# One core of a chained graph network: setup stages placed beside dense work, deeper attention buffers, and a late scaling moved to GpSimd

### What is the reference?

```python
x = layernorm(x + gat(x))        # 3 layers: h = x @ W; softmax over the edges of a row (and a loop); sum; elu
x = layernorm(x + sage(x))       # [x, mean of x[src]] @ W.T + b
x = layernorm(x + relational(x)) # relu(sum of (x @ W_kind)[src] + x @ W_self + bias)
x = layernorm(x + attention(x))  # 8 heads over the edges that end in a row, then @ Wo.T + bo
```

### Which lines change?

Four things change together.

1. The edge setup, the run masks and the counts become stages like the others, with dense groups beside them; they use the PSUM banks that edge stages use.
2. From group 50 on the last scaling of a dense group (rows times their inverse deviation) is issued on GpSimd instead of VectorE, and the store waits for that.
3. The attention pass has three buffers instead of two for all that it keeps in SBUF (its two output banks stay two), and a norm's wait for its previous use stands ahead of its statistics instead of its shift.
4. The whole order table is new. TensorE's dense steps (13 make a group) in each stage, as groups:

| stage | before | after |
|---|---|---|
| edge setup, masks, counts | 0 | 3.5 |
| first rows | 40.6 | 40.8 |
| GAT 1: softmax, sums | 5.4, 34.0 | 4.5, 25.4 |
| list of positions | 0.2 | 0.3 |
| gather of scores for GAT 2 | 7.0 | 23.5 |
| GAT 2: softmax, sums | 5.7, 25.8 | 3.4, 19.7 |
| gather of scores for GAT 3 | 15.5 | 23.9 |
| GAT 3: softmax, sums | 5.7, 21.8 | 3.7, 16.5 |
| SAGE, relational | 21.1, 13.2 | 20.2, 10.7 |
| attention | 0 | 0 |

GpSimd's order in the first of the two gather stages (a capital is the four gathers of a chunk, a small letter a dense step):

```diff
     {
-        "gpsimd":
-            "ABCDEFGHIJKLMNOPQRSTABCDEFGHIJKLMaNObPQRcSTdABeCDEfFGgHI",
+        "gpsimd":
+            "AmBpCnDqoEFGprHqsIJKtrLaMsNbOtPQacRdSbTAeBcfCDdEEegFGfhHiIJgjKLhMiNkOjlPmQRkSnTlAmBoCDnpqEFoGrHI",
     },
```

The code:

```diff
...
+POOL_SCALES_FROM = 50
...
         skip = self.repeated if b == self.full else 0
-        sp.wait_ge(self.outed[0], self.outed.at(0, b))
+        if b < POOL_SCALES_FROM:
+            sp.wait_ge(self.outed[0], self.outed.at(0, b))
+        else:
+            sp.wait_ge(self.pool_outed[0], self.pool_outed.at(0, b - POOL_SCALES_FROM))
         sp.dma_start(self.rows(self.out, b)[skip:P, :], self.XT[skip:P, k, :]).then_inc(self.stored[k], 16)
...
         self.nc.gpsimd.tensor_tensor(self.XT[:, k, :], self.XT[:, k, :], self.E[:, k, :], ALU.add).then_inc(self.joined[0], 1)
+        if b >= POOL_SCALES_FROM:
+            yield
+            self.scale_rows(pool, b, self.pool_outed)
+
+    def scale_rows(self, engine, b, done):
+
+        k = b % LANES
+        engine.wait_ge(self.rooted[3], self.rooted.at(3, b))
+        engine.tensor_tensor(tiles_of(self.XT[:, k, :]), tiles_of(self.XT[:, k, :]),
+                             self.root[:, k, 3, :].unsqueeze(2).broadcast_to([P, T, D]), ALU.mult).then_inc(done[0], 1)
 
     def vector_reduce(self, dve, b, n, which):
         k = b % LANES
@@ -842,10 +893,9 @@
         last.then_inc(self.shifted[0], 1)
         yield
         self.vector_reduce(dve, b, 2, 3)
-        yield
-        dve.wait_ge(self.rooted[3], self.rooted.at(3, b))
-        nc.vector.tensor_tensor(tiles_of(self.XT[:, k, :]), tiles_of(self.XT[:, k, :]),
-                                self.root[:, k, 3, :].unsqueeze(2).broadcast_to([P, T, D]), ALU.mult).then_inc(self.outed[0], 1)
+        if b < POOL_SCALES_FROM:
+            yield
+            self.scale_rows(dve, b, self.outed)
 
...
-def edge_setup(nc, a, w, e, ps, sig, sb):
...
+    spread = ps[:, EDGE[0]:EDGE[2], :].rearrange("p b (f n) -> p (b f) n", n=ROWS // 2)
+    assert NTP <= ROWS // 2
...
-    with nc.Block() as block:
-        @block.gpsimd
-        def _(pool):
-            nc.gpsimd.memset(fill[:, :], -1).then_inc(padded[0], 1)
-            nc.gpsimd.memset(idx[:, :, 0, :], 0)
-            nc.gpsimd.memset(idx[:, :, 1, :], e.n_nodes)
-            nc.gpsimd.memset(idx[:, :, 2, :], e.n_nodes + 1)
-            nc.gpsimd.memset(idx[:, :, 3, :], 0).then_inc(padded[0], 1)
-            nc.gpsimd.iota(w.slot_i[:, :], pattern=[[P, NT]], base=0, channel_multiplier=1).then_inc(numbered[0], 1)
-            pool.wait_ge(numbered[0], numbered.at(0, 0))
...
+    def gpsimd(pool, _):
+        yield
+        nc.gpsimd.memset(fill[:, :], -1).then_inc(padded[0], 1)
+        nc.gpsimd.memset(idx[:, :, 0, :], 0)
+        nc.gpsimd.memset(idx[:, :, 1, :], e.n_nodes)
+        nc.gpsimd.memset(idx[:, :, 2, :], e.n_nodes + 1)
+        nc.gpsimd.memset(idx[:, :, 3, :], 0).then_inc(padded[0], 1)
+        nc.gpsimd.iota(w.slot_i[:, :], pattern=[[P, NT]], base=0, channel_multiplier=1).then_inc(numbered[0], 1)
+        yield
+        pool.wait_ge(numbered[0], numbered.at(0, 0))
+
...
+    def vector(dve, _):
+        yield
+        nc.vector.memset(none[:, :], 0.0)
+        nc.vector.memset(before[:, :, :], 0.0).then_inc(cleared[0], 1)
+        yield
+        dve.wait_ge(loaded[0], loaded.at(0, 0, len(srcs) - 1))
+        nc.vector.tensor_copy(idx_f[:, :, :, :], idx[:, :, :, :]).then_inc(converted[0], 1)
+        yield
+        dve.wait_ge(converted[0], converted.at(0, 0))
+        nc.vector.tensor_tensor(tied[:, :, :], idx_f[:, :, 1, :], idx_f[:, :, 2, :], ALU.is_equal)
+        nc.vector.tensor_tensor(tied_f[:, :, :], idx_f[:, :, 1, :], idx_f[:, :, 2, :], ALU.is_equal)
+        nc.vector.tensor_copy(kind[:, :, :], idx_f[:, :, 3, :]).then_inc(compared[0], 1)
+        yield
+        dve.wait_ge(turned[0], turned.at(0, 0, 0))
+        for f in range(3):
+            last = nc.vector.tensor_copy(col[:, f, :], spread[:, f, 0:NTP])
+        last.then_inc(columned[0], 1)
...
+    run_lines(nc, beside, 1, sync=sync, vector=vector, tensor=tensor)
     sig.end(1)
...
     def stats_of(self, dve, c, s, rows):
+        if c:
+            dve.wait_ge(self.normed[0], self.normed.at(0, c - 1, s))
         for j in range(T):
             last = self.nc.vector.bn_stats(self.stats[:, s, j, :], rows[:, j, :])
         last.then_inc(self.tallied[0], 1)
@@ -1398,8 +1473,6 @@
 
     def shift_of(self, dve, c, s, mask=None):
         dve.wait_ge(self.powered[0], self.powered.at(0, c, s))
-        if c:
-            dve.wait_ge(self.normed[0], self.normed.at(0, c - 1, s))
...
+DEEP = 3
...
-    Y, R = take(2, T, D), take(4, T, D)
-    F, Q, G, K, X, V, S, Z, N0, O = (take(2, ROWS) for _ in range(10))
-    link = sb("att_link", [P, 2, ROWS], BF16)
-    gathered, link_in, rows_in, rows_out = sig.gather(AHEAD, per=T), sig.dma(2), sig.dma(2), sig.gather(4, per=T)
+    Y, R = take(DEEP, T, D), take(4, T, D)
+    F, Q, G, K, X, V, S, Z, N0, O = (take(DEEP, ROWS) for _ in range(10))
+    link = sb("att_link", [P, DEEP, ROWS], BF16)
+    gathered, link_in, rows_in, rows_out = sig.gather(AHEAD, per=T), sig.dma(DEEP), sig.dma(DEEP), sig.gather(4, per=T)
...
-        c, i, u = chunk(q), q % 2, q // 2
+        c, i, u = chunk(q), q % DEEP, q // DEEP
         yield
         if u:
-            sp.wait_ge(flipped[0], flipped.at(0, q - 2))
+            sp.wait_ge(flipped[0], flipped.at(0, q - DEEP))
         sp.dma_start(Y[:, i], chunk_rows(w.y_table[2], e, c, 1)).then_inc(rows_in[i], 16)
         if u:
-            sp.wait_ge(summed[0], summed.at(0, q - 2))
+            sp.wait_ge(summed[0], summed.at(0, q - DEEP))
         sp.dma_start(link[:, i, :], dram_ap(w.link_dram, c * ROWS + 1, [[0, P], [1, ROWS]])).then_inc(link_in[i], 16)
...
-        bank = ps[:, OUT + i, :]
-        if u:
+        bank = ps[:, OUT + q % 2, :]
+        if q >= 2:
             pe.wait_ge(norm.normed[0], norm.normed.at(0, q - 2))
...
                              ).then_inc(queried[0], 1)
         yield
         act.wait_ge(clipped[0], clipped.at(0, q))
         if u:
-            act.wait_ge(counted[0], counted.at(0, q - 2))
+            act.wait_ge(counted[0], counted.at(0, q - DEEP))
         nc.scalar.activation(X[:, i, :], X[:, i, :], ACT.Exp).then_inc(exped[0], 1)
...
@@ -2437,16 +2520,16 @@
     edge_tables(nc, w, e, sb)
     with ExitStack() as tmp:
         dense_weights(nc, a, w, ps, sig, sig.buffers(tmp))
-    with ExitStack() as tmp:
-        edge_setup(nc, a, w, e, ps, sig, sig.buffers(tmp))
-    with ExitStack() as tmp:
-        run_masks(nc, w, e, ps, sig, sig.buffers(tmp))
-    with ExitStack() as tmp:
-        segment_counts(nc, w, e, ps, sig, sig.buffers(tmp))
     line = DenseLine(nc, a, w, ps, sig, sb, out)
     w.scattered, w.found = sig.gather(1, per=e.tiles), sig.gather(1, per=e.tiles)
     sig.keep()
     beside = Beside(line)
+    with ExitStack() as tmp:
+        edge_setup(nc, a, w, e, ps, sig, sig.buffers(tmp), beside)
+    with ExitStack() as tmp:
+        run_masks(nc, w, e, ps, sig, sig.buffers(tmp), beside)
+    with ExitStack() as tmp:
+        segment_counts(nc, w, e, ps, sig, sig.buffers(tmp), beside)
     beside.add("gpsimd", positions(nc, w, e))
     with ExitStack() as tmp:
         first_rows(nc, a, w, e, ps, sig, sig.buffers(tmp), beside)
```

More of the change, by code:

```diff
@@ L112 @@
+        "scalar":
+            "abacbbdababcacbacdbcacbdabcd",
         "gpsimd":
[L113 to L116, removed]
+            "cd",
@@ new lines @@
+    {
+        "sync":
+            "chAAAAAAdAiejfkAgA",
+        "tensor":
+            "gdedAAAAdAfAAheefeegeefgeffhfgfifAAffifAAjgghgjgiggAgAgghkhihjhhijhhiAhj",
+        "scalar":
+            "decdAAAAdAAdAedfedgeefegehfgfefhefgfeeffiiffffgAgjghjggigggghgghihjhkhhijihh",
+        "gpsimd":
+            "zzzzzzzzzzzzzzzfzzzzzzzzzzzzzzzzzzzzzzzzgzzzzzzzzzzzzzzzzzzzzhzzzzizzzzjz",
+        "vector":
+            "cAcdefdddffdfefggefggeAheAeAeAfAAfAgAAfAfgAfAfAghiAiAAgAAghAhgAghAhgijgijhiijjijjhA",
+    },
@@ L130 @@
         "tensor":
-            "att",
+            "pnon",
         "scalar":
-            "tbta",
+            "nonp",
+        "gpsimd":
+            "zzzzzzz",
         "vector":
@@ new lines @@
+            "mKmLmLMnmompLmMMNqMNNOnoqNnnOnOPnnopOoPnPnQnooPoQQoRrooQRRSorRSSTpsTSTATpAsApBqprpApBpBCqpBpCCDpqCqD"
+            "DEtqqDqEqEFrqsqtEqFFGaFGGHrsaGrrHrHIrrstHsIrIrJrssIsJJsKbssJKKLsbKLLMtcMLMNMtNcNtOatbtNtOtOPatOtPPQt"
+            "aPaQQRdaaQaRaRSbacadRaSSTeSTTAbceTbbAbABbbcdAcBbBbCbccBcCCcDfccCDDEcfDEEFgdEFFGgdFdGdGdHedGdHHIedfdH"
+            "dIIhIefegh",
+        "scalar":
+            "iijhijhkiAhijkhijijABiAklAAilABiCjkjBiBBkBkCDkjmlCmjCCDCEjkkDjDDEDFnknEkEEEFGklFFkGHFFGGGolGoHlImlnl"
+            "HlHHIHJlmlIIIIJKlmJlJJJKlLmmKmlKKmKLmMnmpoLpLmLLMmNmMmMMMNOqnoNqNnNnNnOPnoOnpOOnPOQonoPoPnoPQPRnooQn"
+            "QQRQSrorRoRRRSTopSSoTASSTTTspTsApBqprpApAABACpqpBBBBCDpqCpCCCDpEqqDqpDDqDEqFrqtsEtEqEEFqGqFqFFFGHars"
```

(203 more changed lines are left out.)

584 lines of the change are left out of this document (220 added, 364 removed).

### What does the profiler show before the change?

One profiled execution on the slowest core, in us unless ns is written; L12 is line 12 of the kernel. 1 busy time (PEld: TensorE's weight loads), 2 busy tenths in 40 slices (PEclk: granted clock), 3 DMA queues, 4 the chain that ended last, 5 costly groups with the idle time before them and its releaser, 6 DMA issues. The chain is left out here.

```text
span 5074.2 us, 70785 instructions
## 1 busy us (share of the span) xinstructions
PE 4047.6 (80%) x21307; PEld 2778.9 (55%) x21307; DVE 3748.5 (74%) x9183; ACT 2851.1 (56%) x7332; POOL 2636.4 (52%) x2517
## 2 busy tenths in 40 slices
PE   2999977888833788985876777799989999967776
PEld 1777755656622466663554444577756666534443
DVE  4666677888931789983679999888878888856665
ACT  1777754665621466662546776788855555434443
POOL 1777777887257233337714444544332223167664
PEclk6999988999966899996978887999999999988887
DMA  1455535644522266652325655566634334422221
GB/s 47 149 154 151 150 88 115 144 136 131 175 76 61 67 168 186 188 162 68 88 79 169 166 166 156 158 184 175 176 113 122 111 113 116 111 80 77 76 74 48
DMA packets 746079, 630.68 MB, mean 124 GB/s; under 512 B 76107, under 2 KB 612003, under 8 KB 745702
## 3 DMA queue, kind: packets, MB, share of 16 engines
q1 hardware_dynamic: 682982, 523.82, 36.1%
q0 software_dynamic: 62720, 102.33, 8.3%
HBM read 362.39 MB, written 265.06 MB: 124 GB/s over the span
## 5 line engine op out<-in xcount | busy, mean ns | idle before, releaser
L1217 POOL DMA_INDIRECT edge_rows<-dram_normed_rows,list_last x588 | 585.0, 995 | 793.8 <-PE banks L1225 521.0
L724 PE MATMUL banks<-centre,line_turned 128*128 128x128 f32 x3136 | 459.4, 294 | 293.1 <-POOL line_turned L802 270.1
L807 DVE TENSOR_REDUCE line_sums<-line_elu 128x4 f32<-128x512 f32 x588 | 396.7, 677 | 334.2 <-ACT line_elu L746 331.2
L724 PEld LDWEIGHTS banks<-centre,line_turned 128*128 128x128 f32 x3136 | 417.0, 205 | 386.8 <-POOL line_turned L802 309.4
L802 POOL TENSOR_TENSOR line_turned<-line_turned,line_elu 128x512 f32<-128x512 f32 x196 | 263.5, 1345 | 578.2 <-DVE line_elu L818 562.3
L758 ACT ACTIVATE line_elu<-banks,gat_bias 128x512 f32<-128x512 f32 x588 | 399.1, 681 | 227.6 <-PE banks L691 222.4
L671 PEld LDWEIGHTS banks<-line_roots,bias_picks 128*128 128x128 f32 x3136 | 417.2, 203 | 147.9 <-ACT line_roots L739 100.8
L671 PE MATMUL banks<-line_roots,bias_picks 128*128 128x128 f32 x3136 | 454.9, 291 | 47.7 <-ACT line_roots L739 41.5
L746 ACT ACTIVATE line_elu<-banks 128x512 f32<-128x512 f32 x392 | 233.0, 594 | 455.4 <-PE banks L724 454.3
L691 PE MATMUL banks<-line_elu,gat_weights 128*128 128x512 f32 x784 | 437.4, 644 | 60.0 <-DVE line_elu L818 47.9
L796 DVE TENSOR_SCALAR line_elu<-line_elu 128x512 f32<-128x512 f32 x588 | 321.1, 549 | 186.5 <-ACT line_elu L758 184.5
(11 more groups left out here) (308 smaller groups left out, 10092.3 us busy)
## 6 DMA issues: line engine op xcount, KB each, us to landing
edge_rows<-dram_normed_rows SPq DMA_DIRECT2D x245, 256.0 KB, 3.5
dram_gat_rows<-gat_rows SPq DMA_DIRECT2D x196, 264.0 KB, 3.4
line_rows<-in_x SPq DMA_DIRECT2D x196, 256.0 KB
dram_normed_rows<-edge_rows SPq DMA_DIRECT2D x196, 256.0 KB, 2.8
out<-line_turned SPq DMA_DIRECT2D x195, 256.0 KB, 2.6
gat_state<-dram_gat_state SPq DMA_DIRECT2D x147, 256.0 KB, 4.2
dram_gat_state<-x_turned SPq DMA_DIRECT2D x98, 256.0 KB
dram_gat_state<-gat_state SPq DMA_DIRECT2D x98, 256.0 KB, 3.0
```

The lines of the kernel that those rows point to most:

```text
L724: last = self.nc.tensor.matmul(self.bank(k)[:, self.tile(j)], self.XT[:, k, self.tile(j)], self.w.centre[:, :], start=True, stop=True)
L807: self.nc.vector.tensor_reduce(self.raw[:, k, n, :], tiles_of(self.E[:, k, :]), AX.X, ALU.add).then_inc(self.reduced[n], 1)
L1217: nc.gpsimd.indirect_dma_start(dst[:, j, :], None, table, bass.IndirectOffsetOnAxis(ap=index[:, c * T + j:c * T + j + 1], axis=0)).then_in ...
```

### What were the times without the change?

| what | value |
|---|---|
| time, median of 3 | 5080.34 us |
| profiled execution: its own time / span | 5076.05 / 5074.2 us |
| granted TensorE clock, mean | 0.901 |
| busy: TensorE, VectorE, ScalarE, GpSimd | 80%, 74%, 56%, 52% |
| dense line, all 196 groups: VectorE | 1739.1 us, 8.9 us a group |
| dense line: ScalarE, GpSimd | 1600.3 us, 263.5 us |
| first instruction of the edge setup / setup, masks and counts | at 45.7 us / to about 100 us |
| attention pass | about 4500 us to the end |

### What was predicted before the run?

One engine after another sets the pace: GpSimd beside gathers alone, VectorE in sums beside dense work. Terms of -230, +95, -30, -30 and -25 sum to minus 220 us, giving 4860 us, range 4760 to 4945.

### What happened to the run time?

The kernel now needs 4.4% less time.

The changed kernel takes 4854.74 us (median of 4 runs, 4852.3 to 4865.47) against 5079.02 us: ratio 0.9561, 95% interval 0.9545 to 0.9578, 224 us less. The prediction was 4860 us, 4760 to 4945.

The account below looks back on a forecast made before the run.

Parts of the forecast that it names:

- 25 groups leave full stages: Late stages: some 25 dense groups leave stages where one costs about 9 us (VectorE alone 8.9): minus 230 us.
- the gather stages grow by their additions and scalings: Gather stages, limited by GpSimd: 25 more additions at 1345 ns and some 45 scalings at the same price: plus 95 us.
- setup beside dense work: Setup, where TensorE is nearly empty (0.95 us in 20): takes in about 3.5 dense groups, minus 30 us.
- scaling off VectorE: 146 groups at 769 ns, 112 us in all; only about 35 lie where VectorE alone is the limit: minus 30 us.
- attention: Attention pass with three buffers: little gain, since GpSimd is nearly full (busy 76.53 us in 100, 74 issues): minus 25 us.
- Slower, because scalings wait in front of gathers: Gather stages and first sums: about 68 scalings wait 4 us each for ScalarE's root; about 5165 us, slower 0.03.

### Why was the prediction right in sum and wrong in its terms?

**Main cause.** Most of the 224 us (5079 to 4855) came from the new order of issue, not from the scaling's move to GpSimd: with all scalings back on VectorE the kernel still takes 4913 us, 166 less than before. The attention pass gives 70 us: with that pass as before the kernel takes 4925 us, and with its third buffer kept but the old order 4935. The other large part is dense groups that moved from full stages into the two stages of gathers. It needs GpSimd's mixed order: with the gathers put first again in one of the two stages the kernel takes 5001 us, and TensorE stands idle for 160 us in one piece. Without more groups the mixed order gives nothing (ratio 1.0007 when it alone is put into the kernel before). The scaling is worth 58 us at most (all scalings on VectorE: 4913 us), the setup beside dense work 24 us by its own run (4879 us, with the setup's groups put in front of the first rows). These three leave 72 of the 224 us, which no run took back alone.

What the moved groups give was not run alone; it is read from the stages of the traces, and the new order inside these stages, which changed with the number of groups, is in the same figures. This is an account, not a test. The late stages other than gathers and attention became 279.5 us shorter. With all scalings on VectorE they were 77.5 us longer again, so 202 us are put down to the 28.8 groups that left them: 7.0 us a group. Of these 3.7 went to the setup and the first rows, 25 to the gather stages, which makes 176 us for the latter. The gather stages grew by 109 us, 27 of them for scalings by the run with all scalings on VectorE. Set beside the forecast:

| term | forecast | by the stages |
|---|---|---|
| 25 groups leave full stages | -230 | -176 |
| the gather stages grow by their additions and scalings | +95 | +109 |
| setup beside dense work | -30 | -4 (groups -26, first rows end 22.5 later) |
| scaling off VectorE | -30 | -77.5 |
| attention | -25 | -74 |

**25 groups moved.** The mechanism was right: the stages took 265.7 and 272.4 us before, 334.0 and 313.3 after, and GpSimd fills them (318 of 334 us in the first, gaps and all). But GpSimd is not the only limit there: without their 47 scalings it had some 45 us less to do, and they became only 27 us shorter. The forecast's 95 us were 34 for additions and 61 for scalings; by these runs they are 82 and 27. What failed above all is the price of a group elsewhere. The forecast took VectorE's 8.9 us and more in every stage. The stages gave 10 us in the sums of GAT 1, about 7 in those of GAT 2 and in the relational pass, and only 3 in the sums of GAT 3 (5.4 groups fewer, 44 us less, of which 27 are the scaling's).

**Scaling off VectorE.** This term was sized too small. The sums of GAT 1 did not care (2 us). In the other two sums stages some 36 scalings cost 57 us when put back, twice their 28 us of work at 0.77 us each, and SAGE and relational, where the forecast gave nothing, 19 us. The forecast counted VectorE's busy time only, 112 us for 146 scalings. Over the whole kernel VectorE is busy only 44.5 us longer with them (3752.5 against 3708.0), so what they cost is mostly waiting and a lower granted clock (0.78 against 0.82 in the sums of GAT 3), not work. Some of that may come from an order that was not made anew for the run, so 77.5 is taken as an upper bound. On GpSimd one scaling took 1094 ns, not the 1345 ns of an addition. With both sides together the forecast had the scaling's move as a loss of 31 us (61 on GpSimd against 30 gained); the run without it says a gain of up to 58.

**Setup beside dense work.** The forecast took the 30 us as free because TensorE was nearly empty there. It was not free: the setup ended at 127.9 us instead of 102.6, and GpSimd, which is full in the first rows, began its gathers 25.5 us later. By the run that puts these groups in front of the first rows it gains 24 us, near the 30, but there the gathers began later still (139.7 us). Against late stages, where a group costs 7 us, it gains about 4. Which of the two is its worth depends on where the groups would be otherwise.

**Attention.** The forecast missed this term by a factor of three. It read 76.53 us of GpSimd in 100, with 0.3 us after each issue, as a full engine, from one stretch of the first half. Over the pass before, 392 issues of 1.04 us with 0.3 us each are 525 us of 604, so 79 us were free. The pass took 530 us after, close to this floor. What had held it was the order of issue (the place of the norm's wait with it) and not the buffers alone, as three buffers in the old order took 611 us; the new order with two buffers was not run. The largest wait of the old order is VectorE's, which stood 3.1 us a chunk in front of the statistics of a projection that TensorE had not made yet; that this one wait was the brake, of all that the new order changed, is not shown. TensorE's granted clock rose with it, from 0.82 to 0.89, and the same 1617 matmuls were busy 33 us less.

**Slower, because scalings wait in front of gathers.** The forecast's way to 5165 us needed 4 us of wait for each of 68 scalings, 272 us. In the first sums and the two gather stages 69 of them waited 11 us together. The run with the gathers first shows the tie itself from the other side: there ScalarE stood 158.72 us for the store of a group whose scaling stood behind 33 chunks of gathers.

So the gain of the moved groups and of the setup was put too high by 68 and 26 us, that of the scaling and of the attention too low by 48 and 49. The sum was right because these errors met, which was luck. That groups moved into the gather stages would be the largest part was foreseen, that the order of the attention pass would be nearly as much was not.

The Trainium skill (PSUM — Partial Sum Buffer, section Engine vs sequencer instructions) calls the queues of ScalarE, VectorE and GpSimd "strict FIFO". By that rule a dense step behind 33 chunks of gathers waits for them all; the traces agree, with 139 us in the kernel before and 160 us with the gathers put first.

### What carries over to other kernels?

A hole in a trace is room, and is worth something only if work from full stages is put into it: spreading its own seven groups over it changed nothing (0.07% longer, within the noise), filling the two with 25 groups gave 176 us elsewhere for 82 us there, by the stages. The same holds for an empty engine: work beside the setup made the setup 25 us longer. Price each moved piece by the stage it leaves, not by one engine's busy time, and an engine with a fixed order by its issues and gaps over the whole stage: 392 x 1.34 us said 79 us were to be had where one stretch seemed full. When more buffers seem to be wanted, look whether the engine waits for a buffer or for the next item of its own order; here three buffers in the old order gained nothing, and with the new one 70 us. An operation moved off a busy engine is not worth its mean time there: 112 us by that reckoning were 44.5 us of busy time and up to 58 us of the whole.

### What did the runs show of the hardware?

Some kinds of instruction on VectorE became cheaper when elementwise work left GpSimd, others did not. First their spread in the changed kernel, over the same 128x512 elements (duration min/median/max in ns):

```profile
L837 DVE TENSOR_SCALAR line_elu<-line_elu x588: 366/426/3121, 68.7 to 4054.3; 128x512 f32<-128x512 f32 x196
```

```profile
L858 DVE TENSOR_REDUCE line_sums<-line_elu x588: 629/679/689, 87.4 to 4138.0; 128x4 f32<-128x512 f32 x196
```

The reduction never takes over 689 ns, the `TENSOR_SCALAR` up to 3121. The mean of the latter was 655 ns in the first gather stage and 474 ns in the SAGE stage:

```profile
L837 DVE TENSOR_SCALAR line_elu<-line_elu 128x512 f32<-128x512 f32 x70 | 45.9, 655 | 55.1 <-ACT line_elu L799 54.6
```

```profile
L837 DVE TENSOR_SCALAR line_elu<-line_elu 128x512 f32<-128x512 f32 x60 | 28.1, 474 | 8.6 <-ACT line_elu L799 8.4
```

With all scalings on VectorE, 23 fewer elementwise operations on GpSimd in that gather stage, the same 70 took 499 ns, while the 72 reductions took 681 ns in both kernels:

```profile
L824 DVE TENSOR_SCALAR line_elu<-line_elu 128x512 f32<-128x512 f32 x70 | 35.0, 499 | 40.8 <-ACT line_elu L786 40.3
```

So moving the scalings away gave VectorE nothing in this stage: it was busy 198.28 us without them and 197.54 us with 24 of them (17.7 us of work), since its other instructions were faster.

The Trainium skill (SBUF — State Buffer, section Who interferes with whom) says that a `tensor_scalar` on VectorE can take a pair of ports that it shares with GpSimd, and blocks or is blocked for whole instructions, while a reduction does not. The durations in both kernels agree, 499 against 655 ns and 681 against 681; no run here shows the ports themselves.

In the gather stages an indirect DMA held GpSimd for 0.94 us at the median and was followed by 0.30 us of nothing before the next. A dense addition or scaling put between two of them started in that gap, and the next DMA followed it by about 0.16 us:

```profile
1368.01 0.94 POOL L1290 DMA_INDIRECT edge_rows<-dram_gat_rows,list_last  x1 [0.30 <-issue]
1368.97 1.05 POOL L852 TENSOR_TENSOR line_turned<-line_turned,line_root 128x512 f32<-128x512 f32 x1
1370.18 0.98 POOL L1290 DMA_INDIRECT edge_rows<-dram_gat_rows,list_last  x1 [0.16 <-issue]
```
